# Attention stage of a two-layer graph kernel: the segment maximum taken over t alone, scores spread with one-pass bf16 products, and a new order of the round

## The edit

The table's rows get, beside t, three bf16 pieces of each head's t, written in the stage that unpacks the sorted edges. As leaky_relu rises everywhere, the maximum of leaky(s + t) over a node's edges is leaky(s + the maximum of t). So the masked scores are gone: `pack_t` copies the pieces of t of the 512 slots, `turn_t` transposes them, `spread_t` lays them out by head, and `bound` forms for each slot column a 128 x 256 PSUM tile: a product of the 0/1 matrix with minus 2^100 on the diagonal plus the product that adds t. One reduction over it gives the maximum of t for both heads. The fp32 products that spread s and m are replaced by one product per slot column in bf16 with s and m cut into three pieces, summed by VectorE. The fall of the maximum moves to ScalarE. The indices are read where they lie, the loops are fully unrolled, and the lags and the order of the steps are new.

```diff
-TW = 260
+PW = TCOL + HEADS
+TW = PW + 3
+TPC = HEADS * PIECES
+TROWS = SUB * TPC
...
+                        act.activation(proj[t % 2][:, :], pP[:, 0:PW], ACT.Copy)
+                        act.activation(TS[:, t, :], pP[:, TCOL:TCOL + 2 * HEADS], ACT.Copy).then_inc(proj_ready, 1)
...
+                    sp.wait_ge(parted, 1)
+                    with nc.allow_non_contiguous_dma(reason="the pieces of two numbers of a row"):
+                        sp.dma_start(wh_table.rearrange("(t p) c -> p t c", p=P)[:, :, PW:TW], t_part[:, :, :]).then_inc(t_out, 16)
+                    sp.wait_ge(t_out, 16)
...
+                    t_of = t_part[:, :, :].bitcast(BF16).rearrange("p t (h i) -> p t h i", i=PIECES)
+                    chain(v.tensor_copy(left[:, :, :], TS[:, :, 0:HEADS]))
+                    for i in range(PIECES):
+                        chain(v.tensor_copy(t_of[:, :, :, i], left[:, :, :]))
+                        if i + 1 < PIECES:
+                            chain(v.tensor_tensor(left[:, :, :], left[:, :, :], t_of[:, :, :, i], ALU.subtract))
+                    v.tensor_copy(SM[:, :, 0:HEADS], TS[:, :, HEADS:2 * HEADS])
+                    v.memset(SM[:, :, HEADS:2 * HEADS], -BIG)
+                    for i in range(PIECES):
+                        v.memset(bit_mask[:, i, :], -2 ** (8 * i))
+                    v.tensor_copy(iota4[:, :, :], iota[:, :, None].to_broadcast([P, P, SUB]))
+                    v.tensor_copy(eps[:, :], eps[:, :]).then_inc(parted, 1)
...
+        member = [carve([SUB, P], BF16) for _ in range(MRING)]
+        other = [carve([P, SUB], BF16) for _ in range(RING)]
...
+            def landed(eng, k):
+                eng.wait_ge(got[k % RING], (k // RING + 1) * (16 * SUB))
+
+            def steps_of(stages):
+                for j in range(GROUPS + LAST):
+                    for lag, fn in stages:
+                        if 0 <= j - lag < GROUPS:
+                            fn(j - lag)
+
+            def group_tiles(k):
+                _, tiles = nc.values_load_multi_w_load_instructions(
+                    gtile[0][0:1, k:k + SUB], engines=(mybir.EngineType.DVE,), min_val=0, max_val=TILES - 1,
+                    skip_runtime_bounds_check_because="a tile's number counts the tiles that start at or in front of the group, less one")
+                return tiles
...
                 @block.gpsimd
                 def _(g):
+                    for k in range(GROUPS):
+                        if k >= RING:
+                            g.wait_ge(agg_ps, k - RING + 1)
                         for c in range(SUB):
-                            g.indirect_dma_start(G[sl][:, c, :], None, wh_table,
+                            g.indirect_dma_start(G[k % RING][:, c, :], None, wh_table,
+                                                 bass.IndirectOffsetOnAxis(ap=slot_idx[0][:, k, c:c + 1], axis=0)).then_inc(got[k % RING], 16)
                 @block.scalar
                 def _(act):
-                    def index(k):
-                        act.copy(idx_ring[sl][:, :], slot_idx[0][:, bass.ds(k.v, 1), :].rearrange("p g j -> p (g j)")).then_inc(idx_ready, 1)
+                    def members(k):
+                        act.wait_ge(otherT, k + 1)
+                        if k >= MRING:
+                            act.wait_ge(expanded, k - MRING + 1)
+                        act.activation(member[k % MRING], pM[:, :, :], ACT.Exp, scale=-BIG).then_inc(member_ready, 1)
+
+                    def falls(k):
+                        act.wait_ge(above_ready, k + 1)
+                        if k >= 2:
+                            act.wait_ge(fade_ready, k - 1)
+                        act.activation(drop[k % 2], above[k % 2], ACT.Relu, scale=-1.0).then_inc(drop_ready, 1)
+
+                    def fades(k):
+                        act.wait_ge(drop_ready, k + 1)
+                        if k >= 4:
+                            act.wait_ge(acc_done, k - 3)
+                        act.activation(fade[k % 4], drop[k % 2], ACT.Exp, scale=-1.0).then_inc(fade_ready, 1)
                     def weigh(k):
+                        act.wait_ge(expo_ready, k + 1)
+                        if k >= 2:
+                            act.wait_ge(agg_ps, k - 1)
                         for h in range(HEADS):
                             for c in range(SUB):
-                                last = act.activation(weight[k.slot(2)][:, h, c, :], other[k.slot(RING)][:, c, :], ACT.Exp,
+                                last = act.activation(weight[k % 2][:, h, c, :], other[k % RING][:, :, c], ACT.Exp,
+                                                      bias=expo[k % 2][:, c, h:h + 1], scale=-BIG)
                         last.then_inc(weight_ready, 1)
+                    steps_of([(4, falls), (2, members), (4, fades), (4, weigh)])
                 @block.tensor
                 def _(pe):
...
+                    def turn_t(k):
+                        pe.wait_ge(t_packed, k + 1)
+                        if k >= 1:
+                            pe.wait_ge(t_spread, k)
+                        pe.transpose(t_turn, t_flat[k % 2], identb[:, :]).then_inc(t_turned, 1)
+
+                    def turn_other(k):
+                        pe.wait_ge(other_ready, k + 1)
+                        if k >= 1:
+                            pe.wait_ge(member_ready, k)
                         for c in range(SUB):
+                            last = pe.transpose(pM[:, c, :], other[k % RING][:, :, c], identb[:, :])
                         last.then_inc(otherT, 1)
 
+                    def bound(k):
+                        pe.wait_ge(t_spread, k + 1)
+                        if k >= 2:
+                            pe.wait_ge(reduced, k - 1)
                         for c in range(SUB):
+                            pe.matmul(pX[k % 2][:, c, :, :], other[k % RING][:, :, c], lowered[:, :, :], start=True, stop=False)
+                            last = pe.matmul(pX[k % 2][:, c, :, :], spread_to[:, c, :], t_row[k % 2][0:TROWS, :, :], start=False, stop=True)
+                        last.then_inc(bounded, 1)
+
+                    def expand(k):
+                        pe.wait_ge(member_ready, k + 1)
+                        pe.wait_ge(cut_ready, k + 1)
+                        pe.wait_ge(t_spread, min(k + 2, GROUPS))
+                        if k >= 1:
+                            pe.wait_ge(summed_at, k)
+                        for c in range(SUB):
+                            last = pe.matmul(pE[:, NARROW * c:NARROW * (c + 1)], member[k % MRING][:, c, :],
+                                             cut[k % 4][:, PIECES - 1:, :].rearrange("p i q -> p (i q)").bitcast(BF16).rearrange("p (x b) -> p x b", b=2)[:, :, 1],
+                                             start=True, stop=True)
+                        last.then_inc(expanded, 1)
 
                     def aggregate(k):
+                        pe.wait_ge(weight_ready, k + 1)
+                        landed(pe, k)
+                        if k >= 2:
+                            pe.wait_ge(acc_done, k - 1)
                         for h in range(HEADS):
                             for c in range(SUB):
+                                last = pe.matmul(pA[k % 2][:, h * HW:(h + 1) * HW], weight[k % 2][:, h, c, :],
+                                                 G[k % RING][:, c, h * HW:(h + 1) * HW], start=(c == 0), stop=(c == SUB - 1))
                         last.then_inc(agg_ps, 1)
+                    steps_of([(4, expand), (2, turn_t), (1, turn_other), (6, aggregate), (2, bound)])
 
...
+                    full = [P, P, SUB]
+                    max_tile, add_tile = [None] * SUB, [None] * SUB
 
                     def others(k):
+                        if k >= RING:
+                            v.wait_ge(weight_ready, k - RING + 1)
+                        v.tensor_tensor(other[k % RING], iota4[:, :, :], slot_locb[0][:, k, None, :].to_broadcast(full), ALU.not_equal).then_inc(other_ready, 1)
+
+                    def pack_t(k):
+                        landed(v, k)
+                        if k >= 2:
+                            v.wait_ge(t_turned, k - 1)
+                        v.tensor_copy(t_flat[k % 2].rearrange("p (c x) -> p c x", c=SUB), G[k % RING][:, :, PW:TW].bitcast(BF16)).then_inc(t_packed, 1)
+
+                    def spread_t(k):
+                        v.wait_ge(t_turned, k + 1)
+                        if k >= 2:
+                            v.wait_ge(bounded, k - 1)
+                        two = [TROWS, HEADS, P]
+                        v.tensor_tensor(t_row[k % 2][0:TROWS, :, :], t_turn[:, None, :].to_broadcast(two),
+                                        of_head[:, :, None].to_broadcast(two), ALU.mult).then_inc(t_spread, 1)
+
+                    def reduce(k):
+                        v.wait_ge(bounded, k + 1)
+                        if k >= 2:
+                            v.wait_ge(top_zs, k - 1)
```

(151 more changed lines are left out.)

110 lines of the change are left out of this document (20 added, 90 removed).

## What the kernel has to compute

```python
h = relu(layernorm(x))
Wh = (h @ W_w + W_b).reshape(N, H, D)
s = einsum('nhd,d->nh', Wh, a_src)
t = einsum('nhd,d->nh', Wh, a_dst)
e = leaky_relu(s[src] + t[dst], negative_slope=0.2)
m = segment_max(e, src, num_segments=N)
ex = exp(e - m[src])
denom = segment_sum(ex, src, num_segments=N)
alpha = ex / denom[src]
agg = segment_sum(alpha[:, :, None] * Wh[dst], src, num_segments=N)
h_prime = where(deg > 0, agg, Wh)      # x = x + h_prime
```

## The kernel as it stood

| what | value |
|---|---|
| time, median of 3 (lowest to highest) | 4221.14 us (4215.0 to 4222.94) |
| profiled execution: time, span | 4214.19 us, 4212.5 us |
| mean granted TensorE clock | 0.903 |
| busy in the span: PE, PEld, DVE, ACT, POOL | 80%, 62%, 66%, 42%, 59% |
| busy in 400 us of the attention stage (1600 to 2000 us): PE, PEld, DVE, ACT, POOL | 384.73, 381.21, 315.34, 233.17, 307.40 us |
| granted clock, share of DMA time in these 400 us | 0.92, 0.40 |

### Its profile

The page is one execution under the profiler, slowest core; times in us unless marked ns, Lnnn a source line. Parts: engine busy times, 40 slices in busy tenths (PEclk is TensorE's granted clock), DMA queues, the critical chain, the costliest instruction groups (busy, mean ns, idle before and its releaser), DMA issues. The chain is left out here.

```text
span 4212.5 us, 83069 instructions
## 1 busy us (share of the span) xinstructions
PE 3372.6 (80%) x19886; PEld 2614.7 (62%) x19887; DVE 2763.4 (66%) x6925; ACT 1766.7 (42%) x5369; POOL 2498.7 (59%) x2953
## 2 busy tenths in 40 slices
PE   0199995799999999999928999999766666666664
PEld 0067774699999999999923444444355554544453
DVE  9989885878777877777775434343355555555553
ACT  0011110456555655555511222222166666666663
POOL 0057675677777777777702333333277777777774
PEclk9999999999998999989868999999977878888886
DMA  3112122344444444443642323232233333333336
GB/s 116 27 22 20 20 20 44 86 100 102 101 101 102 101 101 101 101 101 101 87 106 91 139 119 139 119 139 119 120 102 103 103 104 103 104 104 103 103 103 126
DMA packets 175653, 400.68 MB, mean 95 GB/s; under 512 B 76126, under 2 KB 106037, under 8 KB 169302
## 3 DMA queue, kind: packets, MB, share of 16 engines
q0 software_dynamic: 126336, 254.22, 25.7%
q1 hardware_dynamic: 49238, 145.51, 9.0%
HBM read 277.27 MB, written 122.20 MB: 95 GB/s over the span
## 5 line engine op out<-in xcount | busy, mean ns | idle before, releaser
L918 POOL DMA_INDIRECT arena<-wh_table,idx_ring x1024 | 1036.2, 1012 | 360.9 <-issue 295.5
L1348 POOL DMA_INDIRECT arena<-rel_table,slot_idx x880 | 847.8, 963 | 279.7 <-issue 173.9
L1404 PE MATMUL rA<-arena 128*128 128x256 f32 x1760 | 618.5, 513 | 337.4 <-DMA arena<-rel_table,slot_idx 182.2
L1404 PEld LDWEIGHTS rA<-arena 128*128 128x128 f32 x1760 | 431.9, 257 | 437.6 <-ACT arena L1371 178.1
L1452 DVE TENSOR_TENSOR X<-X,rA 128x256 f32 x880 | 369.3, 420 | 492.8 <-PE rA L1404 490.8
L1298 PE MATMUL qH<-arena,hT 128*128 128x512 f32 x1568 | 687.7, 596 | 0.0
L1156 POOL TENSOR_TENSOR inv_deg<-inv_deg,arena 128x16 f32 x880 | 260.3, 296 | 648.1 <-POOL inv_deg L1156 428.9
L936 ACT ACTIVATE arena<-arena,expo 128x128 f32<-128x128 bf16 x2048 | 623.1, 390 | 5.8 <-DVE expo L1063 5.8
L996 PE MATMUL pA<-arena 128*128 128x129 f32 x4096 | 576.8, 299 | 0.9 <-ACT arena L936 0.9
L366 POOL DMA_INDIRECT records<-arena x156 | 352.2, 2258 | 349.6 <-ACT arena L407 305.0
L996 PEld LDWEIGHTS pA<-arena 128*128 128x128 f32 x4096 | 532.6, 210 | 1.1 <-ACT arena L936 1.1
(11 more groups left out here) (231 smaller groups left out, 4926.4 us busy)
## 6 DMA issues: line engine op xcount, KB each, us to landing
rel_table<-arena SPq DMA_DIRECT2D x49, 2048.0 KB, 6.2
arena<-wh_table,idx_ring POOLq DMA_INDIRECT x1024
arena<-rel_table,slot_idx POOLq DMA_INDIRECT x880
wh_table<-proj SPq DMA_DIRECT2D x49, 130.0 KB, 2.3
arena<-wh_table SPq DMA_DIRECT2D x49, 130.0 KB, 2.1
X<-in_x SPq DMA_DIRECT2D x1, 6144.0 KB
out<-X SPq DMA_DIRECT2D x1, 6144.0 KB
arena<-in_L_gnn_W_r SPq DMA_DIRECT2D x2, 2048.0 KB
```

What stands on the lines that cost most here:

```text
L918: g.indirect_dma_start(G[sl][:, c, :], None, wh_table, bass.IndirectOffsetOnAxis(ap=idx_ring[sl][:, c:c + 1], axis=0)).then_inc(got[sl], 16)
L1348: g.indirect_dma_start(G1[k % RING][:, c, :], None, rel_table, bass.IndirectOffsetOnAxis(ap=slot_idx[1][:, k, c:c + 1], axis=0)).then_inc( ...
L1404: pe.matmul(qA[c][:, 0:DIM], W1[sl][:, c, :], G1[k.slot(RING)][:, c, :], start=True, stop=True).then_inc(agg1, 1)
```

## Expected

It took GpSimd's gathers to bound the attention stage, with a 1280 us floor. From 4221 us it took 15 (waits), 24 (slower gathers) and 12 (tail), added 5 (preparation): 4175 us, 4125 to 4235 in 8 cases of 10.

## Timing with the edit

Slower: a run takes 9.0% more time than it did.

The changed kernel takes 4597.29 us (4596.73 to 4599.78), against 4220.53 us before (both medians of four executions): a ratio of 1.0896 with a 95% interval of 1.0877 to 1.0915. It is slower by 377 us.

What follows compares the result with a forecast made beforehand.

Steps and rivals of the forecast that it cites:

- all the work of the other engines is off the path: Attention stage: once TensorE is no longer level with GpSimd, work of the other engines no longer sets the time.
- some 19 us of waits of the gathers: Attention stage: gathers' waits for other engines, 7/500 of 1347 us = 19 us, of which 15 us go.
- 1280 us as the floor of the gathers: Attention stage: 1024 gathers at an undisturbed 1.25 us each stay as a floor, since none is removed or shortened.
- TensorE's round of some 4.2 us: TensorE in the attention stage: fewer fp32 products and bf16 in place of fp32 transposes, 4.2 us against 5.3.
- VectorE staying near 4.4 us a round: VectorE in the attention stage: loses two masks, gains small operations, stays near 4.4 us, under the gathers' 5.0.
- The other side as I named it: VectorE and TensorE hand-offs in fixed order make a round 5.4 us, stage 1382 us, kernel 4256 us; slower: chance 0.12.
- the 4175 us of my sum: Whole kernel: 4221 - 15 - 24 - 12 + 5 = 4175 us.
- where I had counted 24: Gathers slowed beside VectorE work cost 48 us; half, 24 us, expected back, since bf16 work of VectorE remains.
- where I had counted 12 us less: End of the attention stage: the tail behind the last gather, 34 us to the last update, shortens by some 12.
- where I had counted 5: Preparation: the new write of the pieces of t and its preparation add some 5 us.
- VectorE's masks: Attention stage: blamed for slower gathers, such as the 1.20 us one beside a mask; slower gathers cost 48 us.

## Looking back

### Why the prediction was wrong

**Main cause.** The changed kernel is slower, 4597 us against 4221, because its new order closes a loop between TensorE and ScalarE within one round (the time in which every engine goes through its list once). ScalarE's weights are begun two rounds ahead of the aggregate (TensorE's sum of the weighted rows) that reads them, with only two buffers, so they wait for the aggregate that TensorE does in that same step; ScalarE's 0/1 matrix stands behind the weights; TensorE's transposes wait for that matrix, and the next aggregate stands behind the transposes. Aggregate, weights, matrix and transposes thus run one after another: 5.54 us in a round with the aggregate at full clock, 7.45 us in one with it at half, 6.76 us on average, against 5.26 us a round before. With ScalarE's weights moved one step later, and nothing else, the kernel took 4186.6 us; with the aggregate moved ahead of the transposes instead, 4187.9 us. Either cut gives back all of the loss and more. Both kernels keep the new products and the unrolled loops, so neither of these made the loss.

**The step that failed.** The prediction said that, once TensorE has less to do than GpSimd, all the work of the other engines is off the path, and that of some 19 us of waits of the gathers (GpSimd's indirect DMAs of the rows) 15 would go. I added up engines one by one and never followed one buffer's wait around the lists. In place of falling, the gathers' wait for the aggregate rose from 8.5 to 525 us, as their buffers came free only when the loop had gone round; the weights waited 926 us for the aggregate. It could be read from the two kernels: the weights of step j are of group j-4 and wait for the aggregate of group j-6, which is the one that TensorE does in step j. Before, both the weights and the aggregate had lag 7, so the weights waited for an aggregate of two steps earlier.

**1280 us as the floor of the gathers.** It holds as a floor: before, the gathers spanned 1347 us, and 1314 us with the weights moved one step later. It did not set the time of the changed kernel, where they spanned 1730 us.

**TensorE's round of some 4.2 us.** This estimate missed too. TensorE was busy 5.10 us a round before (678 us in 133 rounds) and 5.78 us after (594 us in 102.75), as the clock fell; with the loop open and the clock at 0.96 it was 4.55 us. But its busy time was not what made the round: leaving out a quarter of it (the product that adds t; busy 433 us of 700 in place of 594) changed the kernel's time by less than 0.1%.

**VectorE staying near 4.4 us a round.** It was busy 3.7 us a round (379 us in 102.75 rounds), and 4.2 before. The comparison that the 0/1 matrix is made from got shorter, 404 ns in place of 685, which I had not counted: it now reads its second operand with step one, not repeated along the innermost axis. The Trainium skill states in "VectorE: DVE Perf Modes", section "What auto-detection actually checks", that an operation can run at double rate if every tensor is 16-bit with step one. The trace agrees in direction: the whole operation became shorter by a factor of 1.7. VectorE was not on the path: the weights waited for it 7.9 us, against 926 us for the aggregate.

**The other side as I named it.** The reason I gave was that VectorE and TensorE hand small results back and forth in fixed order, with 5.4 us a round and 4256 us. The kind of cause was near, a fixed order with waits across engines, but the pair was TensorE and ScalarE, and the size was far too small.

**The clock, which the sum left out.** With every aggregate at full clock the loop would take 256 x 5.54 = 1418 us against 1347 us before, some 71 us more (an estimate from the two round lengths). The remaining 310 us or so come with the lower granted clock, 0.71 in place of 0.92 in 1200 to 1900 us; in a round at 0.5 the aggregate took 3.76 us, in one at 1.0 2.00 us. Three idle products a round put into TensorE's gap raised the clock to 0.86 and took 134 us off, so the clock has a part in the cost; that its part is 310 us is worked out, not measured alone. The Trainium skill, "TensorE: Matmul & The Clock Gate", section "A second HAM failure mode: psum-queue depth-cycling", reports a kernel in which frequent small pauses between groups of matmuls made the clock swing between its two levels. The trace agrees in that the clock swings between 0.5 and 1.0 with no wait of TensorE over 1.6 us in 1200 to 2400 us. But the amount of pause alone does not order the clocks: with the product that adds t left out, TensorE was busy 62% of the time at a clock of 0.74, against 85% at 0.71. What exactly makes the clock fall here stays open.

**The terms of the sum, read where the loop is open.** With the weights one step later the kernel came to 4186.6 us, near the 4175 us of my sum, but by other terms, so that nearness is in part luck. The gathers took 952 ns in the mean in place of 1012, so 62 us of busy time went where I had counted 24. Their waits for others did not fall by 15 us: the 7.6 us for copied indices went, but those for the aggregate rose from 8.5 to 38.1 us. The fixed waits ahead of each gather grew by 7 us, as fewer gathers waited for another engine. The tail behind the last gather stayed at 34 us, where I had counted 12 us less. The preparation cost 2 us, where I had counted 5.

The 62 us also had another source than the one I named. I had blamed VectorE's masks. In the trace of the kernel before a gather beside the masks is as short as any other (the first pair), and the long one runs beside the small operation that takes the minimum for the fall of the maximum (L1057, the second pair):

```profile
1705.64 0.94 POOL L918 DMA_INDIRECT arena<-wh_table,idx_ring  x1 [0.30 <-issue]
1705.98 1.29 DVE L1033 SCALAR_TENSOR_TENSOR arena<-arena,e_rec 128x512 f32<-128x512 bf16 x2
...
1706.89 1.20 POOL L918 DMA_INDIRECT arena<-wh_table,idx_ring  x1 [0.30 <-issue]
...
1707.19 0.16 DVE L1057 TENSOR_SCALAR drop<-above 128x2 f32<-128x2 f32 x1
```

So it is throughout 1200 to 1900 us: 84 gathers overlap a mask but neither L1057 nor the comparison behind it and took 0.95 us in the mean, 82 overlap the comparison alone and took 0.97 us, and 133, one a round, overlap all three and took 1.20 us. The change moved L1057 to ScalarE. That it is this operation, and not the three together, fits the rows but was not tested by a run.

### What to carry to other kernels

In a kernel of lists with lags, busy times give only a lower bound of the round. For every buffer, write down in which step its old content is read for the last time. Where the engine that refills the buffer waits for that read in the same step, follow what stands behind the waiting work in each list; if this leads back to the read, add up the loop at both clock levels. Then one lag or one swap in a list can be worth more than all the work that was removed: here one lag was worth 411 us, while the whole change with the loop open gained 37 us against the kernel before.

### What I had not expected of the hardware

- TensorE at 85% busy in the stage was granted a clock of 0.71, at 89% with the loop open 0.96, and three useless products a round made the kernel 134 us faster.
- The gathers' median stayed at 946 to 949 ns in every kernel measured, but with the new VectorE work their mean over the stage fell from 1012 to between 946 and 952 ns. Before, one gather a round took about 1.2 us in the mean, always one that ran beside a VectorE operation on 128 x 2 numbers (and its two neighbours), while those beside the large masks alone took 0.95 us. The Trainium skill, "SBUF — State Buffer", section "SBUF: two separate sides", states that VectorE and GpSimd share one pair of ports, held for a whole instruction; a VectorE operation takes the pair in a two-port mode, or, against a GpSimd operation that reads SBUF, with two operands in SBUF. The masks, with two operands in SBUF, did not lengthen the gathers here; whether the small operation ran in a two-port mode no row shows, and no run took it away alone.
